# Mixture of experts on rows sorted by expert, with the second linear attention and norm planned into the same block

**Trace summary.** The page is one execution under the profiler, slowest core; times in us unless marked ns, Lnnn a source line. Parts: engine busy times, 40 slices in busy tenths (PEclk is TensorE's granted clock), DMA queues, the critical chain, the costliest instruction groups (busy, mean ns, idle before and its releaser), DMA issues. The chain is left out here.

```text
span 2465.2 us, 47255 instructions
## 1 busy us (share of the span) xinstructions
PE 2050.2 (83%) x18364; PEld 1243.2 (50%) x18428; DVE 1461.0 (59%) x2823; ACT 1030.6 (42%) x1548; POOL 584.9 (24%) x572
## 2 busy tenths in 40 slices
PE   3888986899588898689958888868995888896898
PEld 1544543577254454357735444435772544453676
DVE  4867773633586777363358677726336866763532
ACT  2355544233335554423334555542333455453332
POOL 1434330100242433010024333311002433322000
PEclk9899999899789998889978989888997899998899
DMA  4300000310220000041022000003102100002210
GB/s 140 59 4 4 3 4 14 120 27 1 56 43 4 4 4 2 14 120 27 1 57 42 4 4 4 2 25 109 27 1 67 32 4 4 4 2 71 62 26 10
DMA packets 82389, 74.58 MB, mean 30 GB/s; under 512 B 18136, under 2 KB 77144, under 8 KB 80728
## 3 DMA queue, kind: packets, MB, share of 16 engines
q1 hardware_dynamic: 78704, 54.64, 10.0%
q10 hardware_dynamic: 3456, 16.78, 1.8%
HBM read 54.22 MB, written 15.07 MB: 28 GB/s over the span
## 5 line engine op out<-in xcount | busy, mean ns | idle before, releaser
L945 ACT ACTIVATE P<-PS 128x1024 f32<-128x1024 f32 (+3 forms) x384 | 306.5, 811 | 330.8 <-PE PS L632 165.7
L801 DVE TENSOR_REDUCE mx<-PS 128x2 f32<-128x1024 f32 (+3 forms) x384 | 362.0, 952 | 79.7 <-PE PS L611 42.9
L1431 ACT ACTIVATE hid_e<-PS,b_e 128x512 f32<-128x512 f32 x256 | 175.5, 687 | 385.9 <-PE PS L1308 385.9
L1318 PEld LDWEIGHTS PS<-w_e,hid_e 128*128 128x128 f32 x2048 | 270.0, 195 | 107.7 <-issue 104.7
L1308 PE MATMUL PS<-xT,w_e 128*128 128x512 f32 x512 | 277.4, 625 | 0.0
L1318 PE MATMUL PS<-w_e,hid_e 128*128 128x128 f32 x2048 | 274.9, 279 | 0.0
L673 PE MATMUL PS<-w_qkv,hT 128*128 128x512 f32 x384 | 208.6, 643 | 2.7 <-ACT V_A L974 2.7
L1067 POOL TENSOR_TENSOR nrm<-nrm,minus_half 128x16 f32<-128x16 f32 x64 | 194.1, 3033 | 5.3
L650 PE MATMUL PS<-P,Vst 128*9 128x512 f32 (+3 forms) x1536 | 169.0, 513 | 24.8 <-ACT P L945 23.8
L290 POOL TENSOR_TENSOR rstd<-var_eps,minus_half 128x8 f32<-128x8 f32 x8 | 13.1, 1636 | 735.7 <-DVE var_eps L284 735.7
L632 PE MATMUL PS<-Qs,Ks 51*128 51x512 bf16 (+3 forms) x768 | 132.5, 346 | 54.9 <-DVE mx L801 39.0
(11 more groups left out here) (193 smaller groups left out, 3850.4 us busy)
## 6 DMA issues: line engine op xcount, KB each, us to landing
parts_dram<-parts SPq DMA_DIRECT2D x96, 128.0 KB, 2.4
w_e<-in_w_e ACTq DMA_DIRECT2D x8, 1024.0 KB, 10.9
w_e<-in_w_e ACTq DMA_DIRECT2D x8, 768.0 KB, 7.1
Ks<-parts_dram SPq DMA_DIRECT2D x96, 64.0 KB
Ks<-parts_dram SPq DMA_DIRECT2D x96, 48.0 KB
Qs<-parts_dram SPq DMA_DIRECT2D x16, 192.0 KB
Qs<-parts_dram SPq DMA_DIRECT2D x16, 144.0 KB
x_tok<-in_x SPq DMA_DIRECT2D x4, 512.0 KB, 4.4
```

The costliest lines, as they stand in the source:

```text
L801: dve.reduce_max(mx[:, G % 2, 2 * p:2 * p + 2, i % 4, lo // 512], two_banks(("ma", "mb"), m, hi - lo), AX.X).then_inc(S("max_read"), 1)
L945: act.activation(P[:, n % NP, :, 0:hi - lo], two_banks(("ka", "kb"), n, hi - lo), ACT.Exp, scale=1.0 / math.sqrt(DH)).then_inc(S("exp"), 1)
L1318: last = pe.matmul(PS[:, DOWN_BANK[n % 2], 128 * i:128 * i + 128], hid[:, u % NH, 128 * i:128 * i + 128], w_e2[:, e, k, :], start=(k == 0 ...
L1431: act.activation(hid[:, k % NH, :], PS[:, k % 2, :], ACT.Gelu, bias=b_e1[:, jobs[k // 4][0], k % 4:k % 4 + 1]).then_inc(S("e_gelu"), 1)
```

**Timings so far.**

| what | value |
|---|---|
| time, median of 3 runs | 2462.43 us (2457.98 to 2466.43) |
| the profiled execution | 2466.9 us, span 2465.2 us |
| PE (TensorE) busy | 2050.2 us, 83% |
| DVE (VectorE) busy | 1461.0 us, 59% |
| ACT (ScalarE) busy | 1030.6 us, 42% |
| POOL (GpSimd) busy | 584.9 us, 24% |
| store of split parts to DRAM (parts_dram<-parts), 128 KB | 2.4 us from issue to landing |

**Computes.**

```python
x = L0_attn_x
xn = _layernorm(x, axis=-1)
x = x + _L0_attn_ref(xn, ...) + _L0_ffn_ref(xn, ...)
xn = _layernorm(x, axis=-1)
x = x + _L1_attn_ref(xn, ...) + _L1_ffn_ref(xn, ...)
...
# _L1_attn_ref: q, k = phi(rope(x Wq)), phi(rope(x Wk)), phi = elu + 1; v = x Wv; per head and row t
num = einsum('bhd,bhde->bhe', q_t, KV); den = maximum(einsum('bhd,bhd->bh', q_t, K_sum), EPS)   # KV, K_sum: sums over rows up to t
...
# _L1_ffn_ref: 8 experts of 128 -> 512 -> 128, the two best gates of each row
gates = xf @ gate_w.T + gate_b
weights, indices = jax.lax.top_k(gates, TOP_K)
weights = jax.nn.softmax(weights, axis=-1)
for e in range(NUM_EXPERTS):
    w_e = jnp.sum(weights * (indices == e), axis=-1, keepdims=True)
    h = jax.nn.gelu(xf @ w1[e] + b1[e], approximate=False)
    out = out + w_e * (h @ w2[e] + b2[e])
```

**Change tried.** The norm block and the second layer's block become one, ordered on each engine by the planner. Every row goes to its two experts only. From the gates VectorE and two kinds of small matmuls (`place`) work out for each row and choice a slot in a list sorted by expert, with each expert's run padded to whole tiles: at most NS = 23 tiles of 128 slots. GpSimd writes the normed rows to their slots in DRAM with 16 indirect transfers (`scatter`); SyncE reads the list back in four loads; per tile TensorE transposes the rows, then applies four up and four down matmuls of the expert that owns the tile, whose up weights SyncE fetches per tile by a register (`fetch`) and whose down weights TensorE picks by a register among all experts' in SBUF. The tile's output goes to DRAM; when all 23 are there, GpSimd reads each row's two outputs back with 16 indirect transfers (`gather`), and VectorE adds them with their gates (`combine`). The sorted list is zeroed in DRAM once before the loop.

The linear attention's arithmetic is the same; its scores take head pairs from two groups of rows, its state is held as 9 columns per head instead of 32, and the matmul of query and state is one per head instead of one per group of four. The casts of the split parts move from VectorE to ScalarE. Output leaves in two halves. The core of the diff:

```diff
+NS = 2 * T // 128 + E - 1
...
+        xg_dram = nc.dram_tensor("xg_dram", (NS * 128, D), F32, kind="Internal").ap()
+        y_dram = nc.dram_tensor("y_dram", (NS * 128, D), F32, kind="Internal").ap()
...
+                    sp.wait_ge(S("hT_zero"), 1)
+                    blank = xg_dram.rearrange("(p s) d -> p (s d)", p=128)
+                    for lo in range(0, NS * D, T):
+                        hi = min(lo + T, NS * D)
+                        sp.dma_start(blank[:, lo:hi], hT[:, 0:hi - lo]).then_inc(S("blank_out"), 16)
...
-                layer_norm(block, x_tok, xs_tok, both, "ln1")
...
-                jobs = [(e, j) for e in range(E) for j in range(2)]
-                UNITS = 4 * len(jobs)
...
+                LOADS = [(s, min(s + 6, NS)) for s in range(0, NS, 6)]
...
+                for q in range(2 * NT):
+                    at.update({("scatter", q): 4.5 + 0.1 * q, ("gather", q): 80.0 + 0.1 * q})
...
+                for s in range(NS):
+                    t = 22.0 + 2.2 * s
...
+                plan2 = Plan((0, 1, 2, 3, 5, 6, 7))
...
+                    add("POOL", "scatter", q, 1.1, [("DVE", "kinds", 0)], landing=2.5)
...
+                    add("PE", "turn_x", s, 0.2, [("SP", "load", s // 6)], uses=("gx",))
+                    add("DVE", "turn_x", s, 0.25, [("PE", "turn_x", s), s >= 2 and ("PE", "up", s - 2)], frees=("gx",))
+                    add("SP", "fetch", s, 0.1, [("DVE", "kinds", 0), s >= NW and ("ACT", "gelu", s - NW)], landing=3.0)
+                    add("PE", "up", s, 0.95, [("DVE", "turn_x", s), ("SP", "fetch", s)], uses=("ue",))
+                    add("ACT", "gelu", s, 1.2, [("PE", "up", s), s >= 2 and ("PE", "down", s - 2)], frees=("ue",))
+                    add("PE", "down", s, 0.95, [("ACT", "gelu", s)], uses=("de",))
+                    add("ACT", "keep_y", s, 0.25, [("PE", "down", s), s >= NY and ("SP", "keep_y", s - NY)], frees=("de",))
+                    add("SP", "keep_y", s, 0.1, [("ACT", "keep_y", s)], landing=2.4)
...
+                    add("POOL", "gather", q, 1.1, [("SP", "keep_y", NS - 1), ("ACT", "split", 7)], landing=2.5)
...
+                        def place(k):
+                            pe.wait_ge(S("chosen"), 2)
+                            free_bank("pf", 0)
+                            pe.matmul(bank("pf", 0, 0, E * (NT + 1)), earlier[:], chosen[:].rearrange("p i e -> p (i e)"), start=True, stop=False, skip_group_check=True)
+                            for i in range(NT):
+                                last = pe.matmul(bank("pf", 0, E * (i + 1), E * (NT + 1)), all_ones[:],
+                                                 chosen[:, i, :].unsqueeze(1).to_broadcast([128, NT - i, E]), start=False, stop=(i == NT - 1), skip_group_check=True)
+                            last.then_inc(S("places"), 1)
+
...
+                        def turn_x(s):
...
+                            pe.wait_ge(S(f"xg_in{s // 6}"), 16)
+                            turn("gx", s, [xg[:, s, :]], "xg_turned")
...
+                        def up(s):
+                            pe.wait_ge(S(f"w_up1_in{s % NW}"), 16 * (s // NW + 1))
+                            pe.wait_ge(S("xgT"), s + 1)
+                            free_bank("ue", s)
+                            for c in range(4):
+                                last = pe.matmul(bank("ue", s, 128 * c, 128 * c + 128), w_up1[:, s % NW, 128 * c:128 * c + 128], xgT[:, s % 2, :], start=True, stop=True)
+                            last.then_inc(S("e_up"), 1)
+
+                        def down(s):
+                            if s == 0:
+                                pe.wait_ge(S("experts_in"), 32)
+                                pe.wait_ge(S("owner_ids"), 1)
+                            e = pe.value_load(owner_ids[0:1, s:s + 1], min_val=0, max_val=E - 1)
+                            pe.wait_ge(S("e_gelu"), 4 * s + 4)
+                            free_bank("de", s)
+                            for c in range(4):
+                                last = pe.matmul(bank("de", s, 0, D), h_exp[:, s % 2, c, :], w_e2[:, bass.ds(e, 1), c, :], start=(c == 0), stop=(c == 3))
+                            last.then_inc(S("e_down"), 1)
+
+                        steps = {"turn_n": turn_n, "gates": gates, "place": place, "turn_gates": turn_gates, "bias": bias, "rotate": rotate, "v": v, "turn_k": turn_k,
+                                 "scores": scores, "out": chunk_out, "state": state, "turn_out": turn_out, "turn_y": turn_y, "project_y": project_y,
+                                 "turn_x": turn_x, "up": up, "down": down}
+                        for step, n in plan2.order["PE"]:
+                            steps[step](n)
...
-                            pe.matmul(PS[:, u % 2, :], w_e1[:, e, 128 * k:128 * k + 128], xT[:, 512 * j:512 * j + 512], start=True, stop=True).then_inc(S("e_up"), 1)
...
-                            for i in range(4):
-                                last = pe.matmul(PS[:, DOWN_BANK[n % 2], 128 * i:128 * i + 128], hid[:, u % NH, 128 * i:128 * i + 128], w_e2[:, e, k, :],
-                                                 start=(k == 0 and i == 0), stop=(k == 3), skip_group_check=True)
-                            last.then_inc(S("e_down"), 1)
...
+                            counts = bank("pf", 0, E * NT, E * NT + E)
+                            link(dve.tensor_tensor(gt[:, 0], counts.unsqueeze(2).to_broadcast(small), steps_of_128.unsqueeze(1).to_broadcast(small), ALU.is_gt))
+                            link(dve.reduce_sum(tiles_of[:], gt[:, 0], AX.X))
+                            link(dve.tensor_tensor(gt[:, 0], tiles_of[:].unsqueeze(1).to_broadcast(small), no_later, ALU.mult))
+                            link(dve.reduce_sum(upto[:], gt[:, 0], AX.X))
+                            link(dve.tensor_tensor(base[:], upto[:], tiles_of[:], ALU.subtract))
+                            link(dve.tensor_scalar(base[:], base[:], 128.0, None, ALU.mult))
+                            dve.tensor_tensor(slot[:], bank("pf", 0, 0, E * NT).rearrange("p (i e) -> p i e", i=NT),
+                                              base[:].unsqueeze(1).to_broadcast([128, NT, E]), ALU.add).then_inc(S("slots_read"), 1)
...
+                            link(dve.tensor_tensor(work, kinds[:], slot[:].unsqueeze(1).to_broadcast(both), ALU.mult))
+                            link(dve.reduce_sum(slots[:], work, AX.X))
+                            dve.tensor_copy(slot_ids[:], slots[:]).then_inc(S("slot_ids"), 1)
...
+                        def combine(i):
+                            dve.wait_ge(y_arrived[i], 32)
+                            before_adding("combine", i)
+                            link(dve.scalar_tensor_tensor(x_tok[:, i, :], y_in[:, i, 0, :], gk[:, 0, i:i + 1], x_tok[:, i, :], ALU.mult, ALU.add))
+                            dve.scalar_tensor_tensor(x_tok[:, i, :], y_in[:, i, 1, :], gk[:, 1, i:i + 1], x_tok[:, i, :], ALU.mult, ALU.add).then_inc(S("x_added"), 1)
...
+                        def gelu(s):
+                            act.wait_ge(S("e_up"), s + 1)
+                            if s >= 2:
+                                act.wait_ge(S("e_down"), s - 1)
+                            for c in range(4):
+                                act.activation(h_exp[:, s % 2, c, :], bank("ue", s, 128 * c, 128 * c + 128), ACT.Gelu, bias=w_up1[:, s % NW, EH + c:EH + c + 1]).then_inc(S("e_gelu"), 1)
+
...
+                        def scatter(q):
+                            i, k = divmod(q, 2)
+                            if q == 0:
+                                pool.wait_ge(S("slot_ids"), 1)
+                                pool.wait_ge(S("normed"), 2)
+                            pool.indirect_dma_start(xg_dram, bass.IndirectOffsetOnAxis(slot_ids[:, k, i:i + 1], 0), xs_tok[:, i, :], None).then_inc(xg_out, 16)
...
+                        def gather(q):
+                            i, k = divmod(q, 2)
+                            if q == 0:
+                                for c in range(NY):
+                                    pool.wait_ge(S(f"y_kept{c}"), 16 * len(range(c, NS, NY)))
+                                pool.wait_ge(S("rot_read"), 4)
+                                for n in range(2):
+                                    pool.wait_ge(S(f"phi_in{n}"), 2)
+                            pool.indirect_dma_start(y_in[:, i, k, :], None, y_dram, bass.IndirectOffsetOnAxis(slot_ids[:, k, i:i + 1], 0)).then_inc(y_arrived[i], 16)
+
+                        steps = {"moments": rstds, "scatter": scatter, "gather": gather}
...
-                        for c, (e0, e1) in enumerate(EXPERT_LOADS):
-                            act.dma_start(w_e1[:, e0:e1], a["w_e1"][:, e0:e1]).then_inc(S(f"experts_in{c}"), 16)
-                            act.dma_start(w_e2[:, e0:e1], a["w_e2"][:, e0:e1]).then_inc(S(f"experts_in{c}"), 16)
...
+                        def fetch(s):
+                            if s == 0:
```

(120 more changed lines are left out.)

586 lines of the change are left out of this document (329 added, 257 removed).

**Outcome.** The edit saved 3.3% of the run time.

| | before | after |
|---|---|---|
| time, median | 2463.77 us | 2380.16 us (2377.5 to 2386.45) |
| ratio, 95% interval | | 0.9667 (0.9641 to 0.9694) |
| span of the profiled execution | 2465.2 us | 2376.1 us |
| the block, first batch (first weight load on SPq to the next batch's x_tok) | 426.54 to 629.07, 202.5 us | 432.19 to 614.32, 182.1 us |
| TensorE busy in the block, and idle | 181.4 and 21.7 us of 203.1 | 111.7 and 71.7 us of 183.4 |

The account below looks back on a forecast made before the run. TensorE was the limit before; the sorted chain was to bound the block after: 127 us plus some 8 us for queues and clock, 135 us a batch. Saving 67 us, four batches 270 us, gave 2196 us, range 2110 to 2290 us.

Parts of the forecast that it names:

- the linear attention, which was to hide beside the sorted chain: In the changed block: the linear attention was expected to hide beside the sorted chain, with no time added for it.
- The forecast for the block: Norm and second layer together: 135 us a batch where there were 202.5 us, saving 67 us.
- the reason for it: TensorE sets the block's time; with 23 expert tiles for 64, its expert matmuls fall from 138 us to about 50 us.
- The first tile at 47 us: Start of the block: rank at 19.9 us, 5 us for counting and slots, then the scatter and loading the list.
- The tiles in 50 us: Expert stretch of the block: the 23 sorted tiles take 50 us.
- Landing, gather, combining and end in 30 us: After the tiles: the last tile lands, 16 gathers plus 2.4 us to land, then 8 us for combining, storing and barrier.
- The unpriced indirect transfer: Scatter and gather on GpSimd: 1.08 us per transfer, taken from six ordinary stores; 16 estimated at 17 us.
- 8 us for queues and the clock: Added to the block's 127 us for in-order queues and a lower clock after the wait for the scatter.
- the dear case: Scatter and gather: each indirect transfer costs GpSimd 3.5 us, adding 77 us a batch, about 2500 us; slower given 0.04.

**Why the prediction was wrong.**

The main cause of the outcome: the linear attention, which was to hide beside the sorted chain and had no price in the sum, cost 34 us a batch, for the larger part because its steps were queued ahead of the tiles. Without the attention the changed block took 148.2 us instead of 182.1. With the same instructions in another order, and the same 111 us of TensorE's work, the kernel took 2284.7 us against 2380.2, so order alone was worth 23 us a batch.

Seen from TensorE, sorting cut its work in the block by 70 us a batch (181.4 to 111.7), but its idle time grew by 50 us (21.7 to 71.7), so that only 20.4 us of the first batch's block were left (202.5 to 182.1). The other order took 24 of these 50 us back. Most of the idle time that is left then lies in the scatter and the gather, beside which that order puts little or no work for TensorE. The forecast for the block was 135 us; of the 47 us that it was short, 34 are the attention and 13 are terms of the chain that were too small.

The direction was right, and so was the reason for it: TensorE had been the limit, and expert work of 138 us a batch became 52 us, where about 50 were forecast. The sum of the block had four terms.

- **The first tile at 47 us** (ranks 19.9, slots 5, scatter 19.4, list 2.4). It came at 81.4 us. The first three were close: the scatter began 25.1 us into the block and its 16 transfers were issued in 21.2 us, where 17 were estimated. The step that failed is the sentence that the linear attention hides beside the chain. It stood in front of the tiles, in two queues at once. On SyncE the read of the list is queued behind 72 restack transfers; with the restacks kept, and the scores and all that follows them left out, the first tile still came 77.5 us into the block. On TensorE the first tile is queued behind 21 of the 32 attention chunks; with the list read 26 us earlier by GpSimd, the kernel still took 2376.6 us. The two are linked, as the chunks themselves wait for the restacks. Without any attention the first tile came at 50.0 us, close to the sum.
- **The tiles in 50 us.** They took 68.1 us. Here the attention was not to blame: without it they still took 65.7 us. The term counted only the matmuls, as if the tiles followed one another without a gap. Part of the gap is a store of a tile's output in front of the next weight fetch in SyncE's queue, which bared the fetch's 2.8 us to landing; with these stores issued by GpSimd, and no attention, the tiles took 60.0 us. Of the remaining 10 us, 8 are TensorE's waits for the other steps of its tiles (4.0 us for Gelu, 3.3 us for the copies of the transposed rows) and 2 are more work of TensorE, which also transposes; no run took these out.
- **Landing, gather, combining and end in 30 us** (2.4, 19.4 and 8). From the last tile to the next batch it was 32.6 us. The unpriced indirect transfer, estimated at 1.08 us from an ordinary store, costs 0.95 us on GpSimd and 0.30 us to the next, so 1.25 us. That the estimate came near was partly luck: the row that it was read from spans six stores with waits between them, 6.46 us, and one of these stores takes 0.52 to 0.60 us.
- **8 us for queues and the clock.** This was a small reserve for what turned out as the largest item, the 34 us of the attention. The clock was at 0.50 during the scatter and at 0.61 as the first tiles ran. For these tiles it cost little beside that: the 16 up matmul instructions of the first two tiles took 3.75 us, the eight of a later tile 1.06 us, so 1.6 us were lost there. What it cost elsewhere in the block was not taken apart.

The range was too narrow for the same reason: the dear case that the prediction names is a dearer indirect transfer (3.5 us each, about 2500 us), not a wrong order.

Why the order was wrong can be read from the planner's code. A step is made to wait for the end of the step of its kind before it, and that end includes the landing. So a scatter of 1.1 us that lands in 2.5 us is planned every 3.6 us and 16 of them in 58 us, where the trace has 1.26 us each; and a restack is planned at 1.0 us, where the trace has 6.7 to 8.5 us. By such a timetable the list is read 85.7 us into the block in any case, and nothing is lost by putting the restacks and most of the attention first. On the chip the list was there some 29 us before its turn. In the planner's own timetable the rule on landing is what counts: with that rule alone changed, the list is read at 48.2 us and 3 chunks of the attention instead of 21 stand ahead of the first tile; with the durations of the trace alone it is read at 88.3 us. These are planned times; on the chip the edits ran only together.

The trace also shows where such a wait sits. The Trainium skill, "DMA: Bandwidth & Descriptors", section "Anatomy of one DMA — SWDGE (gpsimd) path", says that the transfer engines do not wait on semaphores and that a wait happens on the issuing sequencer before dispatch. This trace agrees: from 498.5 to 501.2 us SyncE's queue issued nothing, while the last restack waited for a score, and the list, ready since about 481 us, waited behind it. That stop is only 2.8 of the 29 us; the rest went mostly with issuing the transfers ahead of the list.

**What to carry to other kernels.**

When work is cut on the engine that was the limit, price the new chain with every other step that shares its in-order queues, not only the steps of the chain: ask for each queue what stands ahead of the first step that is ready. Compare a planner's entries with the durations of the trace, issue apart from landing, before its order is trusted; here the same instructions in an order planned that way were worth more (95.5 us) than the change itself (83.6 us). If two queues each hold a step, undoing one shows little of the cost: 3.6 and 32.5 us here, where both together held 124.1 us.

**What the runs showed of the hardware.**

- An indirect transfer of 128 rows of 512 bytes holds GpSimd for about 0.95 us, with 0.30 us to the next, and a gather lands 2.5 us after its issue. An ordinary 64 KB store holds GpSimd for 0.54 us and SyncE for 0.32 us.
- Short transfers cost their queue: 18 restacks of 32 to 96 KB held SyncE for 6.7 us or more, 0.37 us each, while the transfer engines were busy for a share of 0.39 (481 to 510 us).
- The Trainium skill, "Trainium Kernel Development and Optimization", section "Key Constraints", says that issuing from several engines only saves the sequencer's issue time. The list read by GpSimd does not test this (2376.6 us against 2380.2), as TensorE's own order held the tiles there. For the stores the gain was of another kind: taking them off SyncE let the fetches behind them go before the tile was done, and 8.2 us of TensorE's waits for fetches in the first batch went to none.
